# Decoder layer with a delta-rule scan: the state's reads and the last updates' reads summed in one PSUM bank

**Profile.** The page is one execution under the profiler, slowest core; times in us unless marked ns, Lnnn a source line. Parts: engine busy times, 40 slices in busy tenths (PEclk is TensorE's granted clock), DMA queues, the critical chain, the costliest instruction groups (busy, mean ns, idle before and its releaser), DMA issues. The chain is left out here.

```text
span 1042.6 us, 17988 instructions; the slowest of 8 cores (1020.3 to 1042.6 us)
## 1 busy us (share of the span) xinstructions
PE 853.4 (82%) x6228; PEld 710.0 (68%) x6228; DVE 659.2 (63%) x2219; ACT 324.2 (31%) x858; POOL 547.8 (53%) x936
## 2 busy tenths in 40 slices
PE   4888878868987988679789886589998995778897
PEld 3777757757886886569678774477767874355683
DVE  1776777766777677668869988647656567114221
ACT  2343342332433344225233432133223321021110
POOL 3247576756566665657657768627565654000000
PEclk9997988786999899789889997689999996689899
DMA  7865445562685766266747631832221025058000
GB/s 184 234 196 152 77 155 103 100 156 76 205 150 153 145 157 155 58 180 140 201 109 173 177 90 31 219 136 63 84 83 56 29 70 184 1 169 306 1 1 20
DMA packets 47433, 129.68 MB, mean 124 GB/s; under 512 B 13104, under 2 KB 15216, under 8 KB 45680
## 3 DMA queue, kind: packets, MB, share of 16 engines
q1 hardware_dynamic: 44500, 125.45, 45.3%
q10 hardware_dynamic: 2844, 3.09, 1.0%
HBM read 126.45 MB, written 2.29 MB: 123 GB/s over the span
## 5 line engine op out<-in xcount | busy, mean ns | idle before, releaser
L1352 POOL TENSOR_TENSOR gs<-gs,D 128x336 f32<-128x336 f32 (+3 forms) x128 | 130.0, 1036 | 58.5 <-DMA gs<-packed_rows 57.1
L1595 DVE TENSOR_TENSOR tmp<-gs,ec 128x240 f32<-128x240 f32 (+7 forms) x480 | 121.9, 254 | 44.9 <-POOL gs L1352 29.8
L1598 DVE TENSOR_TENSOR ec<-ec,tmp 128x240 f32<-128x240 f32 (+7 forms) x480 | 128.7, 268 | 16.6
L1273 POOL TENSOR_TENSOR D<-D,A 128x32 f32<-128x32 f32 (+6 forms) x224 | 100.6, 449 | 15.8
L769 PE MATMUL qkvb<-xnT,wt 128*128 128x131 f32 x576 | 84.8, 303 | 10.8 <-DVE z L1476 8.9
L769 PE MATMUL ag<-xnT,wt 128*128 128x128 f32 x672 | 91.4, 286 | 0.0
L769 PE MATMUL yacc<-xnT,wt 128*128 128x131 f32 x576 | 81.5, 295 | 10.3 <-DVE z L1476 10.1
L769 PEld LDWEIGHTS qkvb<-xnT,wt 128*128 128x128 f32 x576 | 79.7, 215 | 14.3 <-issue 11.8
L769 PEld LDWEIGHTS ag<-xnT,wt 128*128 128x128 f32 x672 | 85.1, 200 | 2.2 <-issue 0.5
L769 PEld LDWEIGHTS yacc<-xnT,wt 128*128 128x128 f32 x576 | 76.5, 208 | 13.5 <-issue 12.3
L1395 POOL TENSOR_TENSOR mL<-mL,mask 128x256 f32<-128x256 f32 (+2 forms) x48 | 31.0, 653 | 103.2 <-ACT mL L1209 103.0
(11 more groups left out here) (235 smaller groups left out, 1742.6 us busy)
## 6 DMA issues: line engine op xcount, KB each, us to landing
wt<-in_wall SPq DMA_DIRECT2D x56, 512.0 KB, 5.5
wt<-in_wall SPq DMA_DIRECT2D x32, 768.0 KB, 6.3
gs<-packed_rows SPq DMA_DIRECT2D x32, 576.0 KB, 5.3
gs<-packed_rows SPq DMA_DIRECT2D x28, 280.0 KB, 5.8
wt<-in_wall SPq DMA_DIRECT2D x24, 256.0 KB, 5.6
Wgu<-in_wgu SPq DMA_DIRECT2D x2, 2816.0 KB, 26.0
bbc<-beta_rows SPq DMA_DIRECT2D x4, 1024.0 KB, 6.1
W<-in_w SPq DMA_DIRECT2D x3, 1024.0 KB, 11.6
```

Of the source, the lines that this page charges most:

```text
L1273: mul = lambda out, x0, x1: chain.link(nc.gpsimd.tensor_tensor(out, x0, x1, ALU.mult))
L1352: nc.gpsimd.tensor_tensor(g, g, view(D, N % 2 * ROWS + ROW_AT[t0], [1, n], [0, qw]), ALU.mult).then_inc(dg_ready, 1)
L1595: chain.link(tt(tm, view(gs, N % NSLOT * 2 * ROWS + QW * ROW_AT[t], [QW * ROW(t), NH], [1, wd]), view(ec, e0, [QW * CH, NH], [0, wd]), ALU ...
L1598: ins = tt(rest, rest, tm, ALU.subtract)
```

**Starting point.**

| | us |
|---|---|
| three runs | 1038.94, 1036.26, 1038.56 (median 1038.56) |
| the profiled execution: its own time / its span | 1044.31 / 1042.6 |
| spans of the eight cores | 1020.3 to 1042.6 |
| busy: TensorE, VectorE, GpSimd, ScalarE | 853.4 (82%), 659.2 (63%), 547.8 (53%), 324.2 (31%) |
| granted TensorE clock, cores' means | 0.889 to 0.901 |

**Reference program.**

```python
def _delta_rule(q, k, v, a, beta):            # 16 heads, DK = DV = 128, 512 tokens, 4 sequences
    def step(St, inp):
        q_t, k_t, v_t, a_t, b_t = inp
        err = jnp.einsum('bhvk,bhk->bhv', St, k_t) - v_t
        St = a_t[..., None] * St - (b_t[..., None] * err)[..., None] * k_t[:, :, None, :]
        o_t = jnp.einsum('bhvk,bhk->bhv', St, q_t)
        return (St, o_t)
    ...
# in _L0_attn_ref: q, k, v = silu(dconv(x @ W, taps of 4)); a, beta, g = sigmoids of projections
    o = _delta_rule(q, k, v, a, beta)
    ...
    return (layernorm(o) * g) @ Wo
# the whole
    x = x + _L0_attn_ref(_layernorm(x), ...)
    x = x + _L0_xattn_ref(_layernorm(x), ctx_2048, ctx_2048, mask, ...)
    x = x + _L0_ffn_ref(_layernorm(x), ...)
```

**Patch.** X and M32 of a group are now added up in the same PSUM bank: the products with the state start it, the products with the last updates close it, with the sign turned in the copy of mL32. In narrow groups the bank is one of its own (the second bank of `ec`), and the 16 products are made in four parts at the first four steps of the fourth chunk; in wide groups they are made in two ring tiles at step 5 of that chunk, and VectorE empties these only at the border. The state is decayed before its reads (GpSimd, third chunk, steps 0 to 3) and not after, and turned at steps 4 to 7 of that chunk. The transposition of the keys and gram32 move from the fourth chunk to the third; the ticks are spread 8, 8, 7, 5 over the chunks in the place of 7, 7, 7, 7; SS is made a group ahead in a second buffer; the decays of the earlier updates of a group leave the nodes for the steps behind them.

```diff
...
-TICKS_PER_CHUNK = 7
...
-        return int(slot[2] < TICKS_PER_CHUNK)
+        return int(slot[2] < TICKS_IN_CHUNK[slot[1]])
...
-STATE_TURN_AT = {("step", 2, s): s for s in range(ADDS)}
+STATE_TURN_AT = {("step", 2, 4 + s): s for s in range(ADDS)}
...
 NSLOT = 2
 ROWS_FIRST = 3
-READ_AT = ("step", 3, 0)
-STATE_READ_AT = ("step", 3, 2)
-GRAM32_AT = ("step", 3, 3)
-KEYS_AT = ("step", 3, 4)
+READ_AT = ("step", 3, 5)
+READ_QUARTER_AT = {("step", 3, s): s for s in range(ADDS)}
+EARLIER_UPDATES_AT = ("step", 3, 1)
+STATE_DECAY_AT = {("step", 2, s): s for s in range(ADDS)}
+GRAM32_AT = ("step", 2, 2)
+KEYS_AT = ("step", 2, 3)
 def state_by_dve(G):
...
-        if G == 0:
-            return [(("gramL8", 0, 0), "A")]
-        return [(("M32", G, i), "D") for i in range(groups_width(G))]
+        return [(("gramL8", 0, 0), "A")] if G == 0 else []
     if slot[0] == "node":
...
-    if slot == READ_AT and not last:
+    if slot == READ_AT and not last and groups_width(G + 1) == 2:
...
         loaded = ctx.enter_context(nc.semaphore("loaded"))
+        borders = lambda G: sum(groups_width(i) for i in range(1, G + 1))
...
+        border_bank = lambda G, n: work[:, ring.at["X", G, n] % NWORK, :] if groups_width(G) == 2 else ec[:, 1, :]
+        def border_emptied(eng, G):
+            if groups_width(G) == 2:
+                eng.wait_ge(work_by["D"], ring.count(("X", G, 1)))
+            else:
+                eng.wait_ge(border_read, G)
...
                     for j in range(4):
                         last = nc.tensor.transpose(out[:, j * P:(j + 1) * P], ST[:, 4 * j + s, :], ident[:])
                     last.then_inc(work_full, 1)
+                def quarter_read(G, s):
...
+                    if s == 0:
+                        if G == 1:
+                            pe.wait_ge(cleared, 1)
+                        else:
+                            border_emptied(pe, G - 1)
+                        if G % NG == 0:
+                            pe.wait_ge(values_ready, heads_by(G // NG))
+                    if G >= 2:
+                        emptied(("S", G - 1, s))
+                    for j in range(NH // ADDS):
+                        h = ADDS * j + s
+                        mm(border_bank(G, 0)[:, h * TS:(h + 1) * TS], Sk[:, s, j, :], view(kbq, of_group(G) * 2 + h * TS, [1, TS]),
+                           start=(s == 0 and j == 0), stop=False, skip_group_check=True)
                 def state_read(name, G):
...
+                                  view(kbq, of_group(G) * 2 + h * TS * qw, [1, TS * qw]), start=(o == 0), stop=False, skip_group_check=True)
                     last.then_inc(work_full, 1)
...
-                    out = bank(name)
+                def updates_read(G):
                     emptied(("UT", G - 1, NCK - 1))
                     emptied(("gram32", G, 0))
-                    for i in range(4 // QW):
-                        j = 4 // QW * name[2] + i
-                        last = mm(out[:, i * P * QW:(i + 1) * P * QW], UT32[:, j, :], view(mL32, j * P * QW, [1, P * QW]),
-                                  start=True, stop=True)
-                    last.then_inc(work_full, 1)
+                    for n in range(QW):
+                        out = border_bank(G, n)
+                        for i in range(4 // QW):
+                            j = 4 // QW * n + i
+                            last = mm(out[:, i * P * QW:(i + 1) * P * QW], UT32[:, j, :], view(mL32, j * P * QW, [1, P * QW]),
+                                      start=False, stop=(i == 4 // QW - 1), skip_group_check=True)
+                        last.then_inc(border_full, 1)
                 def diagonals(name, G):
...
-                        pe.wait_ge(state_decayed, 4 * (G + 1))
+                        pe.wait_ge(cleared, 1)
+                        if G:
+                            pe.wait_ge(state_decayed, ADDS * G)
...
+                    if slot[0] == "enter" and G:
+                        updates_read(G)
                     for name, _ in scan_tiles(G, slot):
                         make(name, slot)
+                    if slot in READ_QUARTER_AT and G + 1 < NGT and groups_width(G + 1) == 1:
...
-                            act.wait_ge(work_by["D"], ring.count(("M32", G - 1, groups_width(G - 1) - 1)))
+                            border_emptied(act, G - 1)
                         for q in range(4):
                             rows = slice(q * TS, (q + 1) * TS)
...
+                                                        src[rows, 0:4 * wd].rearrange("p (j t) -> p j t", j=4), ACT.Copy, scale=-1.0)
                         last.then_inc(work_by["A"], 1)
...
-                    nc.gpsimd.tensor_tensor(RX[:], view(RR, r0, [NCK + 1, NH], [1, NCK]), before, ALU.mult).then_inc(prods_ready, 1)
+                    nc.gpsimd.tensor_tensor(R23[:, q, :], whole_of(2), whole_of(3), ALU.mult).then_inc(prods_ready, 1)
...
-                    a0 = of_group(G)
-                    chain.link(nc.gpsimd.memset(view(SS, 1, [CH, NC], [2, CH // 2]), 1.0))
-                    chain.link(nc.gpsimd.tensor_copy(view(SS, 0, [CH, NC], [2, CH // 2]), view(A, a0 + 1, [CH, NC], [2, CH // 2])))
+                    if G >= 2:
...
+                    chain.link(nc.gpsimd.tensor_copy(view(SS, s0, [CH, NC], [2, CH // 2]), view(A, a0 + 1, [CH, NC], [2, CH // 2])))
                     for i in range(2):
-                        s = view(SS, 4 * i, [CH, NC], [1, 2])
...
-                def decay_state(G, quarter):
-                    if quarter == 0 and G:
-                        pool.wait_ge(work_full, ring.at[("S", G, ADDS - 1)] + 1)
-                    p0, n = quarter * NH // 4, NH // 4
-                    s = ST[:, p0:p0 + n, :]
-                    nc.gpsimd.tensor_tensor(s, s, view(RR, (G % 2 * NH + p0) * (NCK + 1) + NCK, [NCK + 1, n], [0, DK]),
+                def decay_state(G, j):
+                    who, count = ring.emptied(ring.at["dS", G - 1, j])
+                    pool.wait_ge(work_by[who], count)
+                    s = view(ST, j * DK, [ADDS * DK, NH // ADDS], [1, DK])
+                    nc.gpsimd.tensor_tensor(s, s, view(RR, (G % 2 * NH + j) * (NCK + 1) + NCK, [ADDS * (NCK + 1), NH // ADDS], [0, DK]),
                                             ALU.mult).then_inc(state_decayed, 1)
...
-                        pool.wait_ge(work_by["D"], ring.count(("M32", G, groups_width(G) - 1)))
+                    if slot == ("step", 0, 7) and G + 1 == FIRST_OUT:
+                        border_emptied(pool, G)
                         nc.gpsimd.memset(mL32[:], 0.0).then_inc(cleared, 1)
-                    if slot == ("enter",):
-                        decays_to_ends(G)
+                    if slot == ("enter",) and G == 0:
+                        decays_to_ends(0)
+                    if slot == ENDS_AT and G + 1 < NGT:
+                        decays_to_ends(G + 1)
                     if slot == ("step", 0, 3) and (G + 1) % NG:
                         decay_products(G + 1)
-                    elif slot[0] == "step" and slot[1] == 2 and slot[2] >= 4 and G + 2 < NGT:
-                        decay_state(G, slot[2] - 4)
+                    elif slot in STATE_DECAY_AT and G and G + 1 < NGT:
+                        decay_state(G, STATE_DECAY_AT[slot])
...
-                def state_read(G):
-                    dve.wait_ge(prods_ready, G + 1)
-                    qw = groups_width(G)
-                    per, wd = NH // qw, qw * CH
-                    for i in range(qw):
-                        src = arrived(("X", G, i))
-                        tt(view(EO, G % 2 * EO_ROW + i * per * TS * qw, [TS * qw, per], [wd, NCK], [1, wd]),
-                           view(work, src, [TS * qw, per], [wd, NCK], [1, wd]),
-                           view(RX, i * per * NCK, [NCK, per], [1, NCK], [0, wd]), ALU.mult).then_inc(work_by["D"], 1)
                 def rows_of(g, k, h0=0, nh=NH):
...
                         dve.wait_ge(o_kept, N - 2 - FIRST_OUT * NCK + 1)
-                    at = N % 2 * COLS
+                    return ec_at(N)
+                def start_chunk(g, ck):
+                    at = chunk_ready(g, ck)
+                    if ck == 1 and G0 + g:
+                        border_emptied(dve, G0 + g)
                     chain.link(tt(by_row(ec, at, QW * CH), by_row(EO, g % 2 * EO_ROW + ck * CH * QW, TS * QW), from_start(ck), ALU.mult))
...
                     marks["step"] = chain.mark(tt(keys, keys, view(U, at_group(c, g) + ck * CH, [TS, NH], [1, CH]), ALU.subtract))
-                def updates_read(g):
+                def start_group(g):
+                    G = G0 + g
                     per, wd = NH // QW, QW * CH
-                    srcs = [arrived(("M32", G0 + g, i)) for i in range(QW)]
-                    tm = lambda i: tmp[:, i * per * wd:(i + 1) * per * wd].rearrange("p (h t) -> p h t", t=wd)
+                    at = chunk_ready(g, 0)
```

(98 more changed lines are left out.)

10 lines of the change are left out of this document (2 added, 8 removed).

**Predicted.** Neither TensorE nor VectorE was taken to bound the scan alone; they wait in turn. Of 57 us VectorE relief at most (41 work, 16.2 waiting), 20 counted: 1038.56 less 20 gives 1018 us, 8 times in 10 between 1001 and 1035.

**After the run.** Run time went up by 2.3%.

| | before | changed |
|---|---|---|
| median us | 1037.41 of 4 runs (1035.08 to 1038.94) | 1062.78 of 4 runs (1057.52 to 1065.3) |
| ratio to before | | 1.0229, 95% interval 1.0183 to 1.0275 |
| profiled execution, time / span | 1044.31 / 1042.6 | 1065.3 / 1063.6 |
| cores' spans | 1020.3 to 1042.6 | 1021.7 to 1063.6 |

The account below looks back on a forecast made before the run.

Parts of the forecast that it names:

- Fewer ticks, no keys and no gram32 in the fourth chunk: Fourth chunk of a group: lighter load brings the last transposition nearer to its data; no separate size given.
- The 20 us of gain: Scan: a bit under a sixth of about 136 us idle time closed, roughly half of the 41 us VectorE work.
- neither engine alone bounds the scan: Scan: TensorE busy 151.00 and VectorE 130.21 of 176.00 us in narrow groups, 199.39 and 153.67 of 242.00 in the last.
- a VectorE saving counts only in part: Scan: VectorE savings count only where TensorE would idle, 25 us of 176.00 in narrow groups, 43 of 242.00 in the last.
- 41 had been counted: VectorE in the scan: read of X 15.3 us, subtractions 11.9 and 5.9, border products of EO with F 7.7.
- VectorE's wait at the borders, booked as falling: VectorE loses its mid-step wait for X, first looking at the border: 3.59 us in one case, 16.2 in all.
- The way to the slower side: Wide groups: 4.08 us of reads on 8 border paths, less some 20 gained: about 1051 us; slower by over 0.3%, chance 0.09.

**Why the prediction was wrong.**

**The measured outcome and its cause.** The forecast was 1018 us, 2% faster; measured were 1062.78 us against 1037.41, 2.3% slower, and 1.3% slower when the kernel was run again on another chip. The cause is one line of the change, the projection ticks spread 8, 8, 7, 5 over a group's chunks instead of 7, 7, 7, 7. With that line alone put back, the ratio to the kernel before fell from 1.0127 (1.0089 to 1.0165) to 1.0009 (0.9945 to 1.0073); put alone into the kernel before, it gave 1.0192 (1.0135 to 1.025).

**The step that failed.** "Fewer ticks, no keys and no gram32 in the fourth chunk bring the last transposition nearer to its data": the spread was booked as help, with nothing on the other side. It cost 14 to 15 us: the cores with a mean clock of 0.885 or more took 1029.6 us on the mean with it and 1014.6 with the old spread, and in the kernel before 1031.0 with it against 1016.9. (A window below is four groups of the scan, its chunks counted 0 to 15, its group borders behind chunks 3, 7 and 11; lengths and waits are means of eight cores.) The traces show three places.

First, the fuller chunk. With eight ticks chunk 5 of the second window holds some 16 more projection products; TensorE is busy 12.4 us there against 9.8, and the chunk takes 13.5 us against 10.6. The chunk behind it gives back 1.4 us of that. Moving each head's VectorE work back to its old chunks left chunk 5 at 13.4 us, so VectorE's doubled work there is not the reason.

Second, a piece that waits. TensorE takes its products in order, and a head's first projection piece waits for convolutions that VectorE runs only at the node that ends a chunk. Where both fall into one chunk, the node's own products stand behind the piece. The new spread brought such a pair to chunk 10: TensorE waits 1.9 us there and the chunk takes 12.1 us against 10.1; in the kernel before the same spread gave a wait of 3.0 us and 13.7 us against 9.9. With heads' work put back and the new ticks kept, chunk 6 got such a pair, TensorE waited 4.5 us in it, VectorE 5.7 us for the node's products behind it, and it went from 9.9 to 17.4 us. In chunk 5 of the changed kernel, where the new spread has a pair too, the wait is 0.6 us.

Third, the border. The fourth chunk had less to do, and VectorE was ready 3.3 and 3.7 us sooner for the third group of the first two windows. But it then waited for that group's rows, 6.4 and 6.0 us against 1.2 and 1.1 with the old spread. ScalarE writes those rows out in the third chunk, two more transfers and a mask follow, and counted from the third chunk's start the packing began 1.9 and 1.3 us later than with the old spread. So these groups began 1.9 and 1.2 us later in the end, and the relief was gone. The prediction never asked what each piece waits for, or which other chain ends at the border.

**What stays open** is how the loss divides between the three. Over the whole scan TensorE's waits for the convolutions took 15.3 us with the new spread and 11.6 with the old, VectorE's waits for rows at the borders 35.6 and 25.4; in the kernel before these went from 10.4 to 17.7 and from 8.6 to 13.8. With 8, 8, 6, 6, which takes one of the two waiting pieces away and leaves the early chunks full, the first wait fell to 8.4 us and the second stayed at 33.8; the cores with a clock of 0.885 or more were still 10.4 us over the kernel before, where 8, 8, 7, 5 was 12.7 over it. This speaks for the full early chunks and the border, and against the waiting piece, as the larger part in the changed kernel. The ratio of that run, 1.0078 (0.9989 to 1.0166), cannot decide it. Nor is the clock out of it: on one chip 16 of 40 cores of the changed kernel had a mean clock of 0.885 or more, 32 of 40 of the kernel before, and 21 of 32 with the old spread.

**The 20 us of gain were the second miss.** The rest of the change, with ticks 7, 7, 7, 7, came to a ratio of 1.0009, or 2.3 us by the cores of steady clock, where 20 us were booked. That neither engine alone bounds the scan, and that a VectorE saving counts only in part, was right. The saving itself was mis-sized: VectorE lost 20.0 us of work where 41 had been counted. The instructions left out were the ones named, but others became longer: the products of EO with F that stayed went from 530 to 619 ns, a head's key products from 363 to 437 and from 342 to 407 ns. And VectorE's wait at the borders, booked as falling, grew from 35.6 to 60.4 us (65.7 with the old spread), since all of the group's start now stands behind the last products.

**Where the expected gain went.** It came in narrow groups and was given back in wide ones. With ticks 7, 7, 7, 7 the first two windows took 342.7 us on the mean of the cores, 356.0 in the kernel before (different chips, and 363.7 in its first profile, so the size is rough), the third 209.4 against 210.0, the fourth 227.5 against 218.9. The clock moved the same way. In the fourth window TensorE ran 49.8 us at half clock in the changed kernel (50.1 with the old spread) and 36.5 before; 13 us at half of full speed are, as an estimate for a TensorE that works all the time, about 7 of the 9 us lost there. In the first two windows it ran 63 us at half clock with ticks 7, 7, 7, 7 and 89 before, which by the same estimate is worth all of the 13 us gained there. Whether the clock or the new order came first was not tried.

**The way to the slower side** was named as the 16 products before the last transposition and the held ring tiles in wide groups, to 1051 us. The time came near it by luck, as the mechanism was another: with own tiles in wide groups the fourth window stayed at 227.2 us, and the mean product taken out of the wait for the ring left the time as it was, 1040.77 against 1041.44 us.

**What to carry to other kernels.**

Where an in-order engine has background work strung between the steps of a critical chain, spreading it anew is a change of its own: the chunk that gets more work grows by it, and for each piece ask what it waits for, and whether that is done only behind products that stand after the piece in the same queue. Relief in one chunk counts only down to the next chain that ends there; here it was a chain of transfers begun a chunk earlier. Read such a thing from all cores: one core's timeline gave 4.7 and 9.0 us for an interval whose means were 6.1 and 6.0. And test such a line alone before it goes in with others: it cost 14 to 15 us, where the rewrite of the whole border without it was worth about 2.

**What the hardware showed unexpectedly.**

- Beside full and half clock, cores showed a granted clock of 0.81 for 98 to 282 us of a profile, always in pairs (0 and 1, 2 and 3, 4 and 5, 6 and 7), in the kernel before as in the others. On core 0 the untouched last stage took 172 us, 98 of them at that level, against 158 us without it. The Trainium skill, in "TensorE: Matmul & The Clock Gate", Part 1, tells of a peak-current limit at 13/16 of the clock once three cores of a die run dense matmuls, held for the whole die. The level, 0.81, agrees; that it took one pair of a die and left the other, as in the changed kernel's first profile (cores 0 and 1, not 2 and 3), does not, and the first profile of the kernel before, on eight cores, had none of it.
- The time of the slowest of eight cores swings with whichever pair is caught; the same kernel's ratio came out as 1.0229 and 1.0127 on two chips, and such spells may be a part of that. The mean of the cores with a clock of 0.885 or more is steadier: by it, on one chip, the spread of the ticks cost 15.0 us in the changed kernel and 14.1 in the kernel before.
- At one and the same border of one kernel, the transfer that spreads the packed rows went out 3.4 to 9.0 us after the packing was issued, depending on the core (mean 6.0; 4.7 to 8.0, mean 6.1, with the other spread of ticks). Weight loads are issued near it. The Trainium skill, in "DMA: Bandwidth & Descriptors", "Issuing engines are not separate DMA queues", says that transfers run on the same 16 DMA engines and interleave with each other, whichever engine started them; no run here shows whether those loads are what makes the interval vary.
